# A fused convolution and session MLP: idle products in the setup, x loaded three pairs ahead, a second stage in groups of 1280 columns, byte masks made by GpSimd

## The edit

- Setup: eight small products before `kernels(1)`, four more in place of one of 256 columns.
- `x` of a pair is asked for three pairs ahead of its use, was two. The ring `xin` still has six slots.
- Second stage: the 128 units of 256 columns are cut in groups of 4, 24 times 5, and 4 units. A group's pieces are 512 or 256 columns wide; TensorE does `hidden` of the next group and then `outputs` of this one. The three pieces of a group have PSUM slots of their own (slot 2, of 256 columns, lies in `ps_k`).
- `xc` has eight slots, four of them in `wl`, which the first stage has left. `z` lies in the last four slots of `xin`, and the setup's small tensors in `wf`.
- Masks: GpSimd makes one of bytes for each pair (1024 columns), after the pair's picks; picks and masks are spread over the bodies. DVE made one for each step in the second stage, from a copy of the time row in PSUM, which ACT wrote; both are gone.
- The last step is 256 columns wide, was 512.

```diff
@@ GpSimd
+            def prepared_in(i, k):
+                if i < 2:
+                    return int(i == 1 and k == PG - 1)
+                return 2 if k == 2 and i < 7 or k == 1 and i in (4, 5) else 1
+            def time_mask(q):
+                nc.gpsimd.tensor_scalar(tmask[:, q, :], row_t[:], cols[:, q, 3:4], None, ALU.is_lt).then_inc(tmask_done, 1)
...
-                    if i == BODIES - 1:
-                        for n in range(2 * k, 2 * k + 2):
-                            pick_weights(i - 1 + n // PG, n % PG)
-                    elif i > 0:
-                        pick_weights(i - 1, k)
+                    first = prepared_before(i, k)
+                    for q in range(first, first + prepared_in(i, k)):
+                        pick_weights(q // PG, q % PG)
+                        time_mask(q)
@@ ACT
-                    if pair_exists(i, k + 2) and i + k // 2 > 0:
-                        load_x(i, k + 2)
+                    if pair_exists(i, k + 3) and i + k > 0:
+                        load_x(i, k + 3)
...
-            nc.scalar.copy(ps_row[:], row_t[:].rearrange("p (n t) -> p n t", n=2)).then_inc(row_done, 1)
@@ DVE, second stage
+            for n in range(XRING - ZRING, XRING):
+                dve.wait_ge(y_stored[n], stores_of(n, PAIRS))
+            for n in range(COUNT):
+                q, own = pieces[n].q, columns(n)
+                dve.wait_ge(mm2_done, n + 1)
+                dve.wait_ge(tmask_done, q + 1)
+                need(dve, stored[q % ZRING], 16 * (q // ZRING))
+                nc.vector.scalar_tensor_tensor(z[:, q % ZRING, own], out_bank(n), b2_col[:], tmask[:, q, own],
                                                ALU.add, ALU.mult).then_inc(z_done, 1)
@@ TensorE, setup
+            def idle_products(count):
+                for _ in range(count):
+                    nc.tensor.matmul(ps_k[:, 1, 0:P], ident[:], ident[:], start=True, stop=True)
             for k in range(1, HELD - 1):
                 transpose_x(0, k)
+            idle_products(8)
             kernels(1)
             pe.wait_ge(xf_done, 1)
             transpose_x(0, HELD - 1)
-            nc.tensor.matmul(ps_k[:, 1, 0:2 * P], ident[:], xf[:, 0, 0, 0:2 * P], start=True, stop=True)
+            idle_products(4)
@@ TensorE, second stage
-            for k in range(2):
-                hidden(k)
-            for q in range(PAIRS):
-                if q + 1 < PAIRS:
-                    for k in range(2 * q + 2, 2 * q + 4):
-                        hidden(k)
-                for k in range(2 * q, 2 * q + 2):
-                    outputs(k)
+            groups = [[n for n in range(COUNT) if pieces[n].group == g] for g in range(len(counts))]
+            for n in groups[0]:
+                hidden(n)
+            for g, group in enumerate(groups):
+                if g + 1 < len(groups):
+                    for n in groups[g + 1]:
+                        hidden(n)
+                for n in group:
+                    outputs(n)
```

More of the change, by code:

```diff
@@ L1 @@
 import math
+from collections import namedtuple
 from contextlib import ExitStack
@@ L10 @@
 F16 = mybir.dt.float16
+U8 = mybir.dt.uint8
 ALU = mybir.AluOpType
@@ L31 @@
 PG = GROUP // 2
-STEPS = 2 * PAIRS
 LEAD = 3
@@ L37 @@
 ZRING = 4
+UNIT = 256
+FIVE = 5
+CRING = 2 * PG
 MAGIC = 1.5 * 2.0 ** 23
@@ L86, in build_program @@
         ones = sb("ones", [P, P])
-        duo_i = sb("duo_i", [P, DUOS, P], I32)
         chan_i = sb("chan_i", [P, 1], I32)
@@ L95, in build_program @@
         bs = sb("bs", [SESS, HID])
-        la = sb("la", [C, N])
-        ai = sb("ai", [C, N])
-        ccs = sb("ccs", [C, N, 2])
         ld = sb("ld", [C, 1])
@@ L102, in build_program @@
         tiny = sb("tiny", [C, 4])
-        terms = sb("terms", [C, 14])
         dt_c = sb("dt_c", [C, 1])
-        small = sb("small", [C, 18, N])
-        stack = sb("stack", [C, 4, P])
         zrow = sb("zrow", [C, P])
@@ L129, in build_program @@
         xl = sb("xl", [P, 2, 2, CH * B], F32R)
+        early_w = wf[:, 4:6].rearrange("p k t -> p (k t)")
+        small = early_w[0:C, 0:18 * N].rearrange("c (k n) -> c k n", n=N)
+        stack = early_w[0:C, 18 * N:18 * N + 4 * P].rearrange("c (q p) -> c q p", q=4)
+        la, ai = (early_w[0:C, 18 * N + 4 * P + n * N:18 * N + 4 * P + (n + 1) * N] for n in range(2))
+        terms = early_w[0:C, 22 * N + 4 * P:22 * N + 4 * P + 14]
+        ccs = early_w[0:C, 20 * N + 4 * P:22 * N + 4 * P].rearrange("c (n v) -> c n v", v=2)
         xf = sb("xf", [P, 2, 2, CH * B])
         xc = sb("xc", [P, PG, T])
-        hid = wf[:, 4:8].rearrange("p k (b t) -> p k b t", b=2)
-        tmask = sb("tmask", [P, 2, HALF], F16)
-        z = sb("z", [P, ZRING, T])
+        hid = wf[:, 3:8].rearrange("p k t -> p (k t)").rearrange("p (g b t) -> p g b t", g=2, b=2)
+        z = xin[:, XRING - ZRING:].rearrange("p s h m t -> p s (h m t)")
+        tmask = sb("tmask", [P, PAIRS, T], U8)
         def xf_of(q):
@@ L144, in build_program @@
         row_i = xc[:, PG - 1, :].bitcast(I32)
+        duo_i = xc[:, PG - 2, 0:DUOS * P].bitcast(I32).rearrange("p (m t) -> p m t", m=DUOS)
         ps_t = ctx.enter_context(nc.psum_tensor("ps_t", [P, 2, 512], F32))
@@ L148, in build_program, with xc_of @@
         ps_k = ctx.enter_context(nc.psum_tensor("ps_k", [P, 2, 512], F32))
-        ps_o = ps_t
-        ps_row = ps_k
         ps_first = [ps_t[:], ps_y[:, 0:2, :], ps_y[:, 2:4, :], ps_t[:]]
-        ps_h = ps_y[:].rearrange("p (s b) t -> p s b t", b=2)
+        def xc_of(q):
+            n = q % CRING
+            return xc[:, n, :] if n < PG else wl[:, n - PG, :].bitcast(F32)
+        early = [(q, n) for q in range(2) for n in range(4)]
+        units = early + [(q, n) for q in range(2, PAIRS) for n in range(4)]
@@ new lines, in build_program, with pieces_of_groups @@
+        counts = [4] + [FIVE] * ((len(units) - 8) // FIVE) + [4]
+        assert sum(counts) == len(units)
+        Piece = namedtuple("Piece", "q start width group slot at")
+        def pieces_of_groups():
+            made, first = [], 0
+            for g, count in enumerate(counts):
+                runs = []
+                for n, (q, u) in enumerate(units[first:first + count]):
+                    joins = runs and runs[-1] == (q, u - 1, 1) and not (g == len(counts) - 1 and n == count - 1)
+                    if joins:
+                        runs[-1] = (q, u - 1, 2)
+                    else:
+                        runs.append((q, u, 1))
+                first += count
+                free, at = [0, 1], 0
+                own = []
+                for q, u, wide in runs:
+                    slot = free.pop(0) if wide == 2 or 2 in [m.slot for m in own] else 2
+                    own.append(Piece(q, u * UNIT, wide * UNIT, g, slot, at))
+                    at += wide * UNIT
+                made += own if g == 1 else sorted(own, key=lambda p: p.slot != 2)
+            return made
@@ new lines, in build_program, with ends_of, before_in_slot, before_group @@
+        pieces = pieces_of_groups()
+        COUNT = len(pieces)
+        def ends_of(q):
+            return 1 + max(n for n, p in enumerate(pieces) if p.q == q)
+        def before_in_slot(n):
+            return max((m + 1 for m in range(n) if pieces[m].slot == pieces[n].slot), default=0)
+        def before_group(g):
+            return sum(p.group < g for p in pieces)
+        def columns(n):
+            return slice(pieces[n].start, pieces[n].start + pieces[n].width)
+        def hid_bank(n, b):
+            p = pieces[n]
+            if p.slot < 2:
+                return ps_y[:, 2 * p.slot + b, 0:p.width]
+            return ps_k[:, b, b * UNIT:(b + 1) * UNIT]
@@ L154, in build_program, with out_bank, hid_of @@
+        def out_bank(n):
+            p = pieces[n]
+            return ps_t[:, p.slot, 0:p.width] if p.slot < 2 else ps_k[:, 1, 0:UNIT]
+        def hid_of(n, b):
+            p = pieces[n]
+            return hid[:, p.group % 2, b, p.at:p.at + p.width]
         in_ld = sem("in_ld")
@@ L207, in build_program @@
         direct_rows = [sem(f"direct_rows{n}") for n in range(2)]
-        xc_loaded = [sem(f"xc_loaded{n}") for n in range(PG)]
+        xc_loaded = [sem(f"xc_loaded{n}") for n in range(CRING)]
         in_ws = sem("in_ws")
         wb_masked = sem("wb_masked")
-        row_done = sem("row_done")
         mm1_done = sem("mm1_done")
@@ L383, in load_pair @@
             def load_pair(q):
-                need(sp, out_done, 2 * (q - PG) + 2)
-                sp.dma_start(xc[:, q % PG, :], xc_rows[q * P:(q + 1) * P, :]).then_inc(xc_loaded[q % PG], 16)
+                if q >= CRING:
+                    sp.wait_ge(out_done, ends_of(q - CRING))
+                sp.dma_start(xc_of(q), xc_rows[q * P:(q + 1) * P, :]).then_inc(xc_loaded[q % CRING], 16)
             def store_pair(q):
-                sp.wait_ge(out_done, 2 * q + 2)
+                sp.wait_ge(out_done, ends_of(q))
```

(108 more changed lines are left out.)

## What the kernel has to compute

```python
def reference(x, lens1, sids, lens2, chans, log_dt, C, log_A_real, A_imag, D, W_sess, b_sess, W2, b2):
    # x: (64 batches, 64 channels, 1024 times) f32
    K = 2 * einsum('hn,hnl->hl', Ct, exp(dtA[:, :, None] * arange(1024))).real     # one kernel for each channel
    y = irfft(rfft(x, 2048) * rfft(K, 2048))[..., :1024] + x * D[:, None]          # causal convolution
    x = x + y * (arange(1024) < lens1[:, None])[:, None, :]
    xm = x * (arange(64) < channel_counts[:, None])[:, :, None]                    # per batch
    h = einsum('bct,bch->bht', xm, W_sess[sids]) + b_sess[sids][:, :, None]        # 64 -> 128
    out = einsum('bht,hs->bst', gelu(h), W2) + b2[None, :, None]                   # 128 -> 64
    return x + out * (arange(1024) < lens2[:, None])[:, None, :]
```

## The kernel as it stood

| | |
|---|---|
| Median of three runs | 410.39 us (409.8 to 412.48) |
| Profiled execution, its own time | 410.99 us |
| Its span in the trace | 409.2 us |
| TensorE busy | 388.9 us, 95% |
| DVE busy | 310.4 us, 76% |
| ACT busy | 237.7 us, 58% |
| POOL busy | 127.3 us, 31% |
| Mean DMA rate | 250 GB/s |
| Chain that ended last | TensorE 85%, ACT 4%, DMA 3%, DVE 2% |

### One profiled run, no edit

One profiled execution on the slowest core, in us unless ns is written; L12 is line 12 of the kernel. 1 busy time (PEld: TensorE's weight loads), 2 busy tenths in 40 slices (PEclk: granted clock), 3 DMA queues, 4 the chain that ended last, 5 costly groups with the idle time before them and its releaser, 6 DMA issues.

```text
span 409.2 us, 6631 instructions
## 1 busy us (share of the span) xinstructions
PE 388.9 (95%) x2178; PEld 256.6 (63%) x2178; DVE 310.4 (76%) x580; ACT 237.7 (58%) x328; POOL 127.3 (31%) x163
## 2 busy tenths in 40 slices
PE   2599999999999999999999999998999999999994
PEld 1478778878887887888788878873323333233331
DVE  6898769797877977877878876452777777877876
ACT  5965653755656647537556543533576666666562
POOL 6301001032112012011101201231567667666665
PEclk9989999999999999999999999999999999999999
DMA  5588969879889789899897897936489999999984
GB/s 113 165 255 272 299 205 319 269 194 345 231 238 327 218 253 307 227 287 270 235 321 236 224 339 214 291 70 167 129 291 263 274 292 271 267 288 285 276 285 175
DMA packets 94288, 102.13 MB, mean 250 GB/s; under 512 B 9142, under 2 KB 78014, under 8 KB 94254
## 3 DMA queue, kind: packets, MB, share of 16 engines
q1 hardware_dynamic: 61694, 85.55, 70.2%
q10 hardware_dynamic: 32560, 16.16, 14.4%
HBM read 67.77 MB, written 33.85 MB: 248 GB/s over the span
## 4 chain that ended last, share of the span: by engine, by line
PE 85%; ACT 4%; ACTq 3%; DMA 3%; DVE 2%; issue 2%; DVEq 0%
PE ps_y L933 34%; PE ps_y L1010 15%; PE ps_t L1018 14%; PE ps_y L930 7%; PE ps_y L939 7%; PE ps_t L875 6%; DMA xin<-in_x 2%; ACTq L493 1%; ACTq L235 1%; PE ps_k L882 1%; ACT L503 1%; DMA xc<-xin 1%; ACT L515 1%; DVE z L856 1%; ACT mag L515 1%
## 5 line engine op out<-in xcount | busy, mean ns | idle before, releaser
L933 PE MATMUL ps_y<-wh,xh 128*128 128x384 f32 (+2 forms) x320 | 110.1, 344 | 0.0
L605 ACT ACTIVATE wf<-ps_y,cols 128x512 f32<-128x512 f32 x128 | 77.6, 688 | 54.1 <-PE ps_y L1010 54.0
L933 PE MATMUL ps_y<-wl,xh 128*128 128x384 f32 (+2 forms) x320 | 104.8, 327 | 0.0
L933 PE MATMUL ps_y<-wh,xl 128*128 128x384 f32 (+2 forms) x320 | 104.4, 326 | 0.0
L482 POOL TENSOR_TENSOR z<-z,xc 128x512 f32<-128x512 f32 x63 | 80.0, 1270 | 45.0 <-DVE z L856 44.9
L520 ACT COPY xf<-ps_t 128x1024 f32<-128x1024 f32 x28 | 28.5, 1017 | 96.4 <-PE ps_t L875 96.4
L457 POOL TENSOR_TENSOR wb<-ws,cols 64x128 f32<-64x128 f32 x64 | 30.9, 482 | 154.8 <-DVE xin L785 104.7
L856 DVE SCALAR_TENSOR_TENSOR z<-ps_t,b_col,tmask 128x512 f32<-128x512 f32 x64 | 47.7, 747 | 31.7 <-PE ps_t L1018 31.7
L781 DVE TENSOR_TENSOR wl<-wf,wh 128x896 fp32r<-128x896 f32 x62 | 68.8, 1116 | 1.9 <-ACT wh L551 1.5
L742 DVE TENSOR_TENSOR xl<-xf,xh 128x1024 fp32r<-128x1024 f32 x30 | 37.0, 1234 | 38.4 <-ACT xh L529 38.0
L1010 PE MATMUL ps_y<-xc,wb 64*128 64x512 f32 x256 | 63.9, 615 | 1.7 <-DMA xc<-xin 1.0
(11 more groups left out here) (147 smaller groups left out, 319.2 us busy)
## 6 DMA issues: line engine op xcount, KB each, us to landing
wf<-kr SPq DMA_DIRECT2D x31, 1024.0 KB, 8.4
xcd<-xin SPq DMA_DIRECT2D x126, 128.0 KB, 5.9
out<-z SPq DMA_DIRECT2D x31, 512.0 KB, 5.3
xc<-xcd SPq DMA_DIRECT2D x30, 512.0 KB, 4.3
xin<-in_x ACTq DMA_DIRECT2D x116, 128.0 KB, 5.8
xin<-in_x SPq DMA_DIRECT2D x12, 128.0 KB, 3.1
wf<-kr SPq DMA_DIRECT2D x4, 256.0 KB, 4.4
ws<-in_L_cond_W_sess SPq DMA_DIRECT2D x2, 256.0 KB, 4.2
```

The lines of the kernel that those rows point to most:

```text
L605: nc.scalar.activation(hid[:, k % 4, b, :], ps_h[:, k % 2, b, :], ACT.Gelu, bias=cols[:, k // 2, b:b + 1]).then_inc(hid_done, 1)
L933: last = nc.tensor.matmul(dst, v[:, xs, h, cols], lags(w, (2 * k + h) % 4, c, duos), start=(c == 0 and t == 0), stop=False)
```

## Measured

Change in run time: -0.54%.

The changed kernel took 408.97 us (408.57 to 410.07), 0.9946 of the kernel before with a 95% interval from 0.9923 to 0.997. In a second comparison, beside the last two experiments, it took 409.27 us, 0.9956 (0.9938 to 0.9974). It is faster by about half a per cent, some 2 us, where 3.9 us were forecast.

What follows compares the result with a forecast made beforehand. TensorE was taken to bound the second stage; 410.4 - 2.0 (groups) - 1.2 (tail) - 0.9 (idle products) - 0.4 (x earlier) + 0.6 (filling) = 406.5 us, between 403.8 and 410.5.

Steps and rivals of the forecast that it cites:

- Larger groups save TensorE's changes between the two kinds of product: Second stage: 0.34 us for the changes between `hidden` and `outputs` paid about 26 times, not 32; about 2.0 us less.
- The filling of the stage costs part of it: Start of second stage: the second group already needs the third pair, loaded back from DRAM late; 0.6 us more.
- The tail gets 1.2 us shorter: End of kernel: DVE's last residual, 1.20 us for 512 columns, its mask product and store are halved; 1.2 us less.
- DVE's masks leave an engine with slack, so that alone gives nothing: Second stage: DVE has slack beside TensorE, so taking its masks away saves no time by itself.
- The idle products save 0.9 us: Setup: products keeping TensorE busy avoid the half clock (0.50) as the first convolution begins; 0.9 us less.
- the sum for the first stage: Setup and first stage: 0.9 us less from idle products plus 0.4 us less from x a pair earlier.
- x three pairs ahead gives 0.4 us: First stage, 48 to 54 us: x a pair earlier recovers part of TensorE's 0.64 us idle; 0.4 us, no more.
- The wait named as the way to a slower kernel: First stage: ACT's x requests wait for an older store, holding TensorE 0.3 us in 27 pairs; about 414 us, chance 0.09.
- GpSimd has room for the masks: First stage: GpSimd can make the masks taken from DVE there; no time of its own in the sum.

Runs made afterwards that it cites:

- the last two experiments: Changed kernel with GpSimd's last two residual sums cut to 16 columns, 408.9 us; changed kernel with the last pair in two pieces of 512 columns, 408.55 us.

## Looking back

### Why the prediction was right about the direction and half right about the size

The change makes the kernel faster by about 2 us of 410, where 3.9 us were forecast, and the cause is TensorE's path: it reaches the second stage 1.44 us earlier in the profiled executions and is through its products there in 120.94 us, where it needed 123.10. Of these 3.6 us, 1.30 us are lost behind the last product, where GpSimd and the stores cannot follow.

**Larger groups save TensorE's changes between the two kinds of product: right.** The prediction took 0.34 us a group for the two changes and got 2.0 us for six groups fewer. The period is 4.65 us for 1280 columns and was 3.78 us for 1024 before. With groups of 1024 put back in the changed kernel it was 3.79 us, so the shorter period comes from the groups and not from the masks taken off DVE: 0.075 us a group, about 1.7 us over the 22 groups in the steady stretch. The Trainium skill, in the page "TensorEngine Tiling (Array Packing)", section "Key Properties", says that changing the tiling mode drains the engine. The trace agrees, in that two records inside a block start 0.43 us after the two before them, and each change between 64-row and 64-column products costs about 0.17 us more.

**The filling of the stage costs part of it: right in kind, more in size.** 0.6 us were put on it. When the fourth group starts, 12.66 us after the first product, the changed kernel has done 14 units of 256 columns of `hidden` and 9 of `outputs`; the old one had as much done after 11.77 us, by interpolation between its group starts at 10.35 and 14.14 us. That is 0.9 us, and 0.8 to 1.2 us over the six traces with such groups. Two waits show there: 0.64 us for the third pair's load, and 0.86 us until DVE has drained a 256-column piece from the bank which a later group writes. With groups of 1024 neither is there, so the larger groups are worth only 0.6 to 1.1 us of products in the end.

**The tail gets 1.2 us shorter: wrong, and this is the step that failed.** The prediction looked at the last instruction, DVE's sum of 512 columns in 1.20 us, and halved it. The end after the last product grew instead, from 4.68 to 5.98 us. TensorE now delivers the last columns faster than GpSimd adds the residual: GpSimd's last four sums run without a gap from 399.22 to 403.81 us. The split gave it 768 columns of the last pair to add, where it had 512, and the store queue one store more. DVE's last piece was added at 402.69 us, and its store, third in line, could not be asked for before GpSimd's was out, at about 404.2 us. Two runs show it. With the last pair in two pieces of 512 columns again the stretch was 5.03 us and the kernel took 408.55 us beside 409.27 us, so the split costs 0.7 us where it was to save some. With GpSimd's two last sums cut to almost nothing the stretch fell by 0.4 to 0.5 us only, because then the three stores queue: the last was asked for 1.2 us after the last sum was done and landed 2.6 us later.

The 1.20 us was not the price of 512 columns either. These lines of the kernel before show GpSimd's last sum, and TensorE's last products:

```profile
399.97 3.10 PE L1018 MATMUL ps_t<-wf,w_s 128*64 128x512 f32 x12
...
401.88 0.75 DVE L844 TENSOR_SCALAR tmask<-ps_k,cols 128x512 f16<-128x512 f32 x1
402.55 0.74 DVE L856 SCALAR_TENSOR_TENSOR z<-ps_t,b_col,tmask 128x512 f32<-128x512 f32 x1
...
403.44 1.08 PE L1018 MATMUL ps_t<-wf,w_s 128*64 128x512 f32 x4 [0.37 <-DVE z L856]
...
404.82 1.26 POOL L482 TENSOR_TENSOR z<-z,xc 128x512 f32<-128x512 f32 x1 [0.18 <-DVE z L856]
```

DVE's last sum ended at 406.63 us, 0.55 us after GpSimd's (406.08). With the last pair in two pieces of 512 columns in the changed kernel it took 1.44 us and again ended 0.55 us after GpSimd's (404.04 and 403.49 us). So the end of DVE's sum hung on GpSimd's backlog, and its own length did not set it. That backlog (0.16 us later after the last product) and the last store (2.2 us to land for 2.1) make up about the 0.3 us by which 5.03 us exceeds the 4.68 us before.

**DVE's masks leave an engine with slack, so that alone gives nothing: wrong at the end.** DVE was idle for a quarter of the time on average, but it did a mask (0.75 us) and a drain of PSUM (0.74 us) for every 512 columns, and at the end, where the `outputs` of the last two pairs follow each other, TensorE waited for the drains. Its last `outputs` of 512 columns, 16 records, took 4.55 us (399.97 to 404.52). Without masks on DVE, the last pair in the same two pieces, they took 3.91 us, so 0.6 us are the masks'; the same columns with the split took 3.61 us (397.31 to 400.92). These 0.9 us are most of the 1.19 us by which the products were shorter even with groups of the old size. No run puts the masks alone back on DVE, so their share is read from the traces. TensorE's gain of 0.9 us here and the loss of 1.30 us behind it make the end 0.4 us longer where 1.2 us less was forecast: nearly all of the 1.6 us that are missing between the forecast (3.9 us) and the two spans (2.3 us).

**The idle products save 0.9 us: so in the profiled execution, but its effect at the end was not shown.** From its first convolution product to the same place in the first pair TensorE needed 2.63 us where it had needed 3.55, since the granted clock was 1.00 for 0.50. But the eight products ended 0.8 us after the data for the next step were there, and the first convolution began 0.46 us later (0.16 to 0.57 us later in the other traces with them). And most executions of the kernel before had no such stretch: of the 52 timed beside the experiments, 34 have a mean granted clock of 0.998 or more, where the profiled one, with about 3.4 us at 0.50, has 0.996. So the term priced one execution, and that the sum for the first stage came out is partly luck. Without the idle products the clock stayed at 1.00 in the profiled execution, but TensorE's idle stretch was shorter there too (1.45 for 1.91 us). That kernel's lead of 0.36 us at 56 us was a lag of 0.66 us at 62 us, for TensorE waited 1.29 us for DVE's factors there. What the idle products are worth at the end stays open: that kernel took 409.59 us beside 408.97 and 409.27 us of the changed one, within the intervals.

**x three pairs ahead gives 0.4 us: right in kind, larger in place.** With two pairs ahead TensorE lost 0.77 us again between the fourth and fifth pair; that kernel took 409.68 us, which does not resolve what reaches the end. The wait named as the way to a slower kernel, ACT held up by the store of an older pair before it may ask for x, shows once, at 51 to 54 us, and TensorE's wait at 62 us, 0.26 us in the kernel before, is 0.27 to 1.00 us with it. It does not come back in each pair, so the slowdown of 8 us did not arise. Setup and first stage together were to give 1.3 us and gave 1.44 us in the profile, 1.0 to 1.7 us over the five traces with both parts; with either part set back one trace each had 0.2 us.

**GpSimd has room for the masks: right.** A mask took 3.19 us in the mean, 102 us in all, and TensorE's pace in the first stage did not suffer.

### What to carry to other kernels

When the engine that sets the pace is made faster, look at its last outputs again: whatever followed at its old pace (here sums on GpSimd and stores in one queue) may become the limit there, and cutting the last piece finer adds instructions to just those queues. Price a tail by the queue of every engine after the last product, not by the length of the last instruction. An engine with slack on average can be the one that is waited for at the end. A lead won early is worth only what passes the next wait that does not depend on it; look for that wait in the trace before adding the lead to the sum.

### What the runs showed of the hardware

DVE's sum of two SBUF tensors is slowed by GpSimd's sums beside it: one of 128x256 took 0.98 us while GpSimd added 128x256 and 128x512, and 0.46 us once GpSimd was cut to 16 columns. GpSimd's 128x512 sum beside it took 1.45 us for 1.27. Two sums of 128x512 on DVE, of 1.20 and 1.44 us, both ended 0.55 us after GpSimd's sum beside them. In the first stage DVE's 128x1024 subtraction rose from 1.23 to 1.35 us in the mean, with GpSimd's masks beside it, and single masks, 2.84 us at the shortest, took up to 4.80 us. The Trainium skill, in the page "SBUF — State Buffer", section "SBUF: two separate sides", says that a DVE operation with two SBUF inputs and a GpSimd operation that reads SBUF exclude each other on a shared pair of ports. The traces agree, with these numbers.

A 128x1024 comparison from f16 to bytes took GpSimd 2.84 us at the least, where DVE had needed 0.75 us for 512 columns out of PSUM, about 1.5 us for as many.
